# Frames loaded once by rows and turned by TensorE in an eight-core audio tower kernel

**Profile.** The page is one execution under the profiler, slowest core; times in us unless marked ns, Lnnn a source line. Parts: engine busy times, 40 slices in busy tenths (PEclk is TensorE's granted clock), DMA queues, the critical chain, the costliest instruction groups (busy, mean ns, idle before and its releaser), DMA issues.

```text
span 106.9 us, 1787 instructions; the slowest of 8 cores (102.8 to 106.9 us)
## 1 busy us (share of the span) xinstructions
PE 88.0 (82%) x616; PEld 62.7 (59%) x616; DVE 66.3 (62%) x146; ACT 57.1 (53%) x98; POOL 47.1 (44%) x59
## 2 busy tenths in 40 slices
PE   0297069878999998489999999965999999998970
PEld 0131055565663763289998996634756777576870
DVE  0000698999665894791559998987465748747230
ACT  0513249007630318692678779998598598265000
POOL 8900009501960338948555277932362255128000
PEclk9999955799999999755999999999589999999999
DMA  1979999773249999998000660577419670000231
GB/s 20 172 196 301 331 263 220 182 293 126 117 117 247 282 305 302 324 303 287 11 3 0 187 212 0 152 249 236 156 37 342 138 273 1 9 0 26 70 127 59
DMA packets 14279, 17.85 MB, mean 167 GB/s; under 512 B 1002, under 2 KB 11984, under 8 KB 14270
## 3 DMA queue, kind: packets, MB, share of 16 engines
q1 hardware_dynamic: 13166, 15.64, 48.4%
q10 hardware_dynamic: 1104, 2.10, 7.3%
HBM read 16.98 MB, written 0.75 MB: 166 GB/s over the span
## 4 chain that ended last, share of the span: by engine, by line
PE 66%; DMA 18%; SPq 4%; ACT 4%; issue 3%; DVE 2%; DVEq 0%; ACTq 0%
DMA x_stage<-in_x_turned 18%; PE acc L364 13%; PE s_bank L364 9%; PE unit_bank L559 8%; PE acc L367 6%; PE acc L448 5%; PE o_bank L497 5%; PE s_bank L367 4%; PE s_bank L485 3%; PE o_bank L364 3%; SPq L272 2%; SPq L276 1%; PE o_bank L367 1%; PE s_bank L479 1%; PE s_bank L405 1%
## 5 line engine op out<-in xcount | busy, mean ns | idle before, releaser
L364 PE MATMUL acc<-weights,acts 128*128 128x512 f32 (+4 forms) x80 | 25.3, 423 | 6.1 <-DVE weights L1067 4.3
L364 PEld LDWEIGHTS acc<-weights,acts 128*115 128x115 f32 (+3 forms) x80 | 14.7, 198 | 15.0 <-issue 11.3
L367 PE MATMUL acc<-weights,acts 128*128 128x512 f32 (+4 forms) x40 | 14.4, 408 | 0.0
L658 ACT ACTIVATE acts<-x_stage,columns 128x368 fp32r<-128x368 f32 x8 | 4.6, 594 | 11.2 <-DMA x_stage<-in_x_turned 11.2
L917 POOL TENSOR_TENSOR qkv<-qkv,cos_all 128x506 f32<-128x506 f32 (+3 forms) x5 | 6.9, 1388 | 7.3 <-DVE swapped L1114 7.3
L896 POOL TENSOR_TENSOR weights<-w_stage,weights 128x512 fp32r<-128x512 f32 x4 | 5.2, 1302 | 10.8 <-ACT weights L662 10.8
L387 PE MATMUL turn_bank<-ones 128*128 128x512 f32 x6 | 5.5, 1083 | 4.6 <-POOL ones L945 4.6
L367 PEld LDWEIGHTS acc<-weights,acts 128*115 128x115 f32 (+3 forms) x40 | 7.7, 197 | 2.1 <-DVE acts L1074 0.2
L927 POOL TENSOR_TENSOR acts<-oT,acts 128x368 fp32r<-128x368 f32 x4 | 3.6, 904 | 8.5 <-ACT acts L760 8.5
L1199 DVE TENSOR_TENSOR columns<-columns 128x16 f32<-128x16 f32 x1 | 0.2, 176 | 11.5 <-DMA gates<-in_gates 11.5
L497 PE MATMUL o_bank<-v_diag,probT 128*128 128x128 f32 x32 | 5.3, 318 | 2.3 <-DVE probT L1157 1.4
(11 more groups left out here) (160 smaller groups left out, 202.0 us busy)
## 6 DMA issues: line engine op xcount, KB each, us to landing
unit_stage<-in_ffn_units SPq DMA_DIRECT2D x3, 1024.0 KB, 6.8
w_stage<-in_ffn_units SPq DMA_DIRECT2D x3, 1024.0 KB, 7.3
row_stage<-in_ffn_units SPq DMA_DIRECT2D x2, 1024.0 KB, 11.0
w_stage<-in_W ACTq DMA_DIRECT2D x3, 512.0 KB, 11.1
x_stage<-in_Wqkv SPq DMA_DIRECT2D x3, 512.0 KB, 7.4
x_stage<-in_x_turned SPq DMA_DIRECT2D x3, 368.0 KB, 19.0
w_stage<-in_Wo SPq DMA_DIRECT2D x1, 1024.0 KB, 12.8
rows_all<-in_rows SPq DMA_DIRECT2D x1, 768.0 KB, 18.0
```

Of the source, the lines that this page charges most:

```text
L364: nc.tensor.matmul(bank, lhs, rhs, start=first and n == 0, stop=False)
L367: return nc.tensor.matmul(bank, lhs, rhs, start=False, stop=last)
```

**Old kernel.**

| | PE | DVE | ACT | POOL |
|---|---|---|---|---|
| busy us of 106.9 | 88.0 | 66.3 | 57.1 | 47.1 |
| share | 82% | 62% | 53% | 44% |

**Task.**

```python
x = x[:, :23 * 16, :].reshape(128, 23, 1024)           # 23 tokens of 16 frames x 64 features
x = layer_norm(x, g1, b1, EPS)                         # over 1024
h = einsum('bpd,dh->bph', x, W) + b                    # 1024 -> 512
h = layer_norm(h, g2, b2, EPS)
# attention, 16 heads of 32, 4 key/value groups, rope, causal within the 23 tokens
h = h + softmax(mask(rope(q) @ rope(k).T * scale)) @ v @ Wo + bo    # q, k, v from _layernorm(h)
# ffn: the weight is made from bits
soft = sigmoid(pweight) - sigmoid(nweight)             # (512, 512, 4)
weight = einsum('oin,n->oi', soft, exps * sigmoid(mask_weight)) * scale
h = h + einsum('bsi,oi->bso', _layernorm(h), weight) + bias
```

**Change tried.** The turned layout is no longer loaded. The row layout comes in four groups of two blocks, three tiles each (12 loads), and TensorE transposes each block by products with the identity into one of three PSUM banks, from which ScalarE and VectorE take the high and the low part; a bank is free again after the low part. The statistics are taken in halves, as the groups arrive. Wqkv has a buffer of its own and its load waits for nothing. The row vectors come once, as 6 KB on one partition, and are spread by three products with a row of ones; ScalarE copies them out. The ffn bias product, two units of bits and the orders of all engines move. Cut to what matters:

```diff
-X_GROUPS = [(0, 1), (1, 1), (2, 2), (4, 2), (6, 2)]
+W_GROUPS = [(0, 1), (1, 1), (2, 2), (4, 2), (6, 2)]
+X_GROUP, X_BANKS = 2, 3
...
-        w_stage, x_stage, row_stage = sb("w_stage", [P, KX * HID]), sb("x_stage", [P, KH * BLOCKS * P]), sb("row_stage", [P, NT * IN_DIM])
+        w_stage, wqkv_stage, row_stage = sb("w_stage", [P, KX * HID]), sb("wqkv_stage", [P, KH * BLOCKS * P]), sb("row_stage", [P, NT * IN_DIM])
...
+        row_line = h[0:1, :, :].rearrange("p a n -> p (a n)")
+        x_bank, row_bank = [unit_bank, o_bank, turn_bank], [s_bank[0], s_bank[1], turn_bank]
...
 sync engine
-            def load_frames(i):
-                at, n = X_GROUPS[i]
-                rows = slice(at * P, (at + n) * P)
-                sp.dma_start(x_raw[:, at:at + n, :], x_turned_in[rows].rearrange("(k p) t -> p k t", p=P)).then_inc(x_here[i], 16)
-
-            def load_rows(j):
+            def load_frames(i, j):
                 t, m = TILES[j]
-                sp.dma_start(x_rows[0:m, j, :], x_rows_in[t:t + m]).then_inc(rows_x_here[j], 16)
+                cols = slice(i * X_GROUP * P, (i + 1) * X_GROUP * P)
+                sp.dma_start(x_rows[0:m, j, cols], x_rows_in[t:t + m, cols]).then_inc(x_here[i], 16)
 
             def load_wqkv(i):
-
-                if i == 0:
-                    sp.wait_ge(x_lo_s, KX)
...
                 elif u == 2:
+                    sp.wait_ge(x_turned, KX)
                     sp.wait_ge(moments["x"], NT)
...
-                sp.dma_start(rows_all[:].rearrange("p a n -> p (a n)"), rows_in.partition_broadcast(P)).then_inc(rows_here, 16)
+                sp.dma_start(row_line, rows_in.unsqueeze(0)).then_inc(rows_here, 16)
...
+            load_frames(0, 1)
+            load_row_vectors()
+            load_gates()
             load_columns()
-            load_frames(0)
...
+            load_frames(0, 0)
+            load_frames(0, 2)
+            load_frames(1, 1)
+            load_tables()
...
             load_wqkv(0)
             load_wqkv(1)
             load_unit(0)
+            load_unit(1)
             load_wqkv(2)
             load_wo()
-            load_unit(1)
+            load_qkv_bias()
             load_unit(2)
...
 TensorE
+            def x_turn(k):
+                pe.wait_ge(ident_set, 1)
+                pe.wait_ge(x_here[k // X_GROUP], 16 * NT)
+                if k >= X_BANKS:
+                    pe.wait_ge(x_lo_s, k - X_BANKS + 1)
+                elif k == X_BANKS - 1:
+                    pe.wait_ge(rows_spread, len(ROWS))
+                for j, (t, m) in enumerate(TILES):
+                    mm = nc.tensor.transpose(x_bank[k % X_BANKS][:, t:t + m], x_rows[0:m, j, k * P:(k + 1) * P], ident[0:m, 0:m])
+                mm.then_inc(x_turned, 1)
+
+            def spread_rows():
+
+                pe.wait_ge(ones_set, 1)
+                pe.wait_ge(rows_here, 16)
+                for i in range(len(ROWS)):
+                    nc.tensor.matmul(row_bank[i][:], ones[0:1, :], row_line[:, i * HID:(i + 1) * HID], start=True, stop=True).then_inc(rows_acc, 1)
...
             def unit_product(u):
 
                 pe.wait_ge(gate_sums_s, PAIR)
+                pe.wait_ge(x_lo_s, KX)
...
             warm_up()
+            spread_rows()
+            x_turn(0)
+            x_turn(1)
+            spread_f_bias()
+            x_turn(2)
+            x_product(2, 0)
             x_product(1, 0)
             x_product(0, 0)
             x_product(0, 1)
-            x_product(2, 0)
+            x_turn(3)
+            x_turn(4)
...
+            x_product(2, 1)
+            fold_turn(0)
+            x_product(1, 5)
+            y_fold(0)
             x_product(1, 6)
-            y_fold(0)
             x_product(1, 7)
-            fold_turn(1)
             y_fold(1)
-            x_product(2, 1)
             x_product(2, 2)
             x_product(2, 3)
             x_product(2, 4)
+            fold_turn(1)
             x_product(2, 5)
-            spread_f_bias()
             x_product(2, 6)
             x_product(2, 7)
             y_fold(2)
+            unit_product(0)
             h_turn(0)
             h_turn(1)
+            unit_product(1)
             project(0)
...
 ScalarE
             def x_high(k):
                 act.wait_ge(columns_here, 16)
-                act.wait_ge(x_here[group_of(k)], 16)
-                nc.scalar.activation(x_hi[:, k, 0:TOK], x_raw[:, k, :], ACT.Copy, scale=extra[:, k, 0:1]).then_inc(x_hi_s, 1)
+                act.wait_ge(x_turned, k + 1)
+                nc.scalar.activation(x_hi[:, k, 0:TOK], x_bank[k % X_BANKS][:, 0:TOK], ACT.Copy, scale=extra[:, k, 0:1]).then_inc(x_hi_s, 1)
...
+            def rows_out(i):
+                act.wait_ge(rows_acc, i + 1)
+                nc.scalar.activation(rows_all[:, i, :], row_bank[i][:], ACT.Copy).then_inc(rows_spread, 1)
...
+            ffn_bias_out()
+            wqkv_high(0)
+            sums_out()
             fold_out(0)
-            sums_out()
-            wqkv_high(0)
-            ffn_bias_out()
+            wqkv_high(1)
+            unit_tanhs(0, 0)
+            unit_tanhs(0, 1)
             fold_out(1)
-            wqkv_high(1)
+            unit_tanhs(1, 0)
+            unit_tanhs(1, 1)
             h_normalise(0)
             h_normalise(1)
             h_high(0)
             h_high(1)
-            unit_tanhs(0, 0)
-            unit_tanhs(0, 1)
             wqkv_high(2)
...
 VectorE
+            def x_statistics(j, i):
+                m = TILES[j][1]
+                for group in range(i * KX // X_GROUP // 2, (i + 1) * KX // X_GROUP // 2):
+                    dve.wait_ge(x_here[group], 16 * NT)
+                nc.vector.bn_stats(stats[0:m, KEYS["x"], j, i, :], x_rows[0:m, j, i * HID:(i + 1) * HID]).then_inc(stats_s["x"], 1)
...
-                nc.vector.scalar_tensor_tensor(out=x_lo[:, k, 0:TOK], in0=x_raw[:, k, :], scalar=extra[:, k, 0:1],
+                nc.vector.scalar_tensor_tensor(out=x_lo[:, k, 0:TOK], in0=x_bank[k % X_BANKS][:, 0:TOK], scalar=extra[:, k, 0:1],
...
             ffn_bias()
+            gates_of_bits()
             w_low(0)
+            x_low(0)
             extra_low()
...
 GpSimd
+            constants()
             clear()
-            constants()
-            pad_early()
             w_low(1)
             w_low(3)
+            spread_tables()
             w_low(5)
...
```

More of the change, by code:

```diff
@@ L172, in audio_tower @@
         unit_total = [unit_bank[:, i * UNIT_OUT:(i + 1) * UNIT_OUT] for i in range(2)]
-        x_here, w_here = ([sem(f"{n}_here{i}") for i in range(len(X_GROUPS))] for n in ("x", "w"))
-        rows_x_here = [sem(f"rows_x_here{j}") for j in range(NT)]
+        x_here = [sem(f"x_here{i}") for i in range(KX // X_GROUP)]
+        w_here = [sem(f"w_here{i}") for i in range(len(W_GROUPS))]
+        x_turned, rows_acc, rows_spread = map(sem, ("x_turned", "rows_acc", "rows_spread"))
         wqkv_here = [sem(f"wqkv_here{i}") for i in range(WQKV_PIECES)]
@@ L208, in group_of @@
         def group_of(k):
-            return next(i for i, (at, n) in enumerate(X_GROUPS) if at <= k < at + n)
+            return next(i for i, (at, n) in enumerate(W_GROUPS) if at <= k < at + n)
         def w_split(engine, k):
@@ L325, in store_tail @@
                 sp.dma_start(out_tokens[t:t + m, cols], h[0:m, TAIL, cols]).then_inc(out_stored, 16)
+            load_frames(0, 1)
+            load_row_vectors()
+            load_gates()
             load_columns()
-            load_frames(0)
[L329 to L335, removed]
+            load_frames(0, 0)
+            load_frames(0, 2)
+            load_frames(1, 1)
+            load_tables()
+            load_frames(1, 0)
+            load_frames(1, 2)
+            load_frames(2, 1)
+            load_frames(2, 0)
+            load_frames(2, 2)
+            load_frames(3, 1)
+            load_frames(3, 0)
+            load_frames(3, 2)
             load_b()
[L337 to L340, removed]
             load_wqkv(0)
@@ L400, in y_fold @@
                 m = TILES[j][1]
+                if j == 0:
+                    pe.wait_ge(f_bias_ready, 1)
                 pe.wait_ge(y_acc, j + 1)
@@ L412, in h_turn @@
                 if j == 1:
-                    pe.wait_ge(f_bias_ready, 1)
+                    pe.wait_ge(y_short_ready, 1)
                 elif j == 2:
@@ L565, in spread_f_bias @@
                 pe.wait_ge(f_diag_ready, 1)
-                pe.wait_ge(y_short_ready, 1)
+                pe.wait_ge(rows_spread, 2)
                 nc.tensor.matmul(s_bank[1][:], ones[:], f_diag.rearrange("p k q -> p (k q)"), start=True, stop=True).then_inc(f_bias_acc, 1)
             warm_up()
+            spread_rows()
[4 more added lines that the diff above has]
+            x_product(2, 0)
             x_product(1, 0)
@@ L577, in _ @@
             x_product(0, 2)
+            x_turn(5)
+            x_turn(6)
             x_product(0, 3)
+            x_product(0, 4)
+            x_turn(7)
             x_product(1, 4)
-            x_product(0, 4)
```

(191 more changed lines are left out.)

7 lines of the change are left out of this document (2 added, 5 removed).

**Forecast.** The prediction took the kernel, where the change acts, as bound first by data, then by TensorE; 108.85 - 5 (ahead of Wqkv's first product) - 1.5 (sums moved into the gap) = 102.4 us, range 99.8 to 105.6.

**After the run.** Faster: a run takes 6.1% less time than it did.

The changed kernel takes 102.1 us (median of 11 runs, 100.9 to 109.1) against 108.4 (10 runs): ratio 0.939, 95% interval 0.935 to 0.944. In some executions the cores of one die show a lower granted clock and the time is longer; the medians include such executions, the ratios leave them out. The profiled execution took 101.5 us; its cores' spans are 96.7 to 99.7 us (102.8 to 106.9 before).

The account below looks back on a forecast made before the run.

Parts of the forecast that it names:

- Wqkv's first product comes 5 us earlier, since 2.2 MB fewer are loaded: Frames' stage to Wqkv: 2.2 of some 5.6 MB fewer moved, stage end near 36.5, first product near 41, 5 us earlier.
- the sum's own terms (12, 16.6, 5 and 2): Frames' stage: start about 12 us, 24 block products of 0.69, turns and folds 5, stalls 2; end near 36.5 us.
- The reading behind it: Before the change, a turned-frames transfer fills 18.98 us until 24.6 us, then TensorE runs block products back to back.
- the danger that the forecast named: Frames' stage: TensorE falls to half clock through added small products, 4 us for turns and spreading; slower had chance 0.04.
- The turning costs TensorE about 4 us and saves 1.5 MB: Frames' stage: eight turns of about 0.5 us each, mostly before the first block product; 1.5 MB of turned frames not loaded.
- Later work is unchanged; two sums in the gap save 1.5 us: From Wqkv on: two sums of bit units, 1 us each, fill the gap, saving about 1.5 us; later work TensorE-bound, unchanged.
- It ends slower if ScalarE's tanhs of unit 1 delay the normalisation: Ahead of the first normalisation: tanhs wait for their late load, 5 us; with half clock about 111 us; slower 0.04.

**Why the total was right and its steps were not.**

**The time** was forecast as 102.4 us, faster; it is 102.1. The gain was to be 6.5 us, 5 of them ahead of Wqkv's first product and 1.5 behind it; it is 6.3, nearly all of it behind. Two misses, 4.6 us too much ahead and 5.9 us too little behind, nearly cancel, so that the total came within 0.3 us is luck. The main cause of the gain is the stretch from Wqkv's first product to the last ffn product, which fell from 57.0 to 49.6 us by full clock and new orders. What mattered of the loads is that Wqkv has its own buffer and comes early; the bytes saved mattered little.

**"Wqkv's first product comes 5 us earlier, since 2.2 MB fewer are loaded."** This step failed. It came 0.4 us earlier (median of the cores, 44.7 to 44.3), which one execution of each kernel does not even resolve. Three things were off. The frames' stage was to start its products at 12 us; it did at 13.4 (median), behind the third turn and the ffn bias product, which took 1.9 us at half clock. From there to the last fold it takes 27.3 us: the 24 block products at 0.69 are 16.6, as in the sum, and the turns, folds and stalls are 10.7 where the sum had 7. And the sum's own terms (12, 16.6, 5 and 2) give 35.6 us, not the 36.5 written; the last fold ended at 40.9. The reading behind it was also too simple: while the transfer of turned frames filled the chain of waits before, TensorE already ran eight of the 24 block products (core 2), so fewer bytes could not take the whole transfer away.

Between 16 and 25 us TensorE stood up to 3.6 us for the third group of frames. Up to the last fold the cores ran at half clock for about 7 us (median), and for 3.5 in the kernel before: the danger that the forecast named, half clock through the small products, came here in part. From the start of the last turn to the last fold TensorE needs 15.2 us of nearly uninterrupted work, of which 14 block products are 9.7 (0.69 each). With the last 1 MB of W issued 3.2 us later the stage ended 1.7 us earlier and the kernel took 100.6 us. So the bytes counted where they stood in front of the frames. The Trainium skill, "DMA: Bandwidth & Descriptors", section "Queues, rings and completion order", says that a DMA engine takes turns between queues that hold work; by that rule W on ScalarE's queue slows the frames on the sync engine's, and the run with W held back agrees.

**"The turning costs TensorE about 4 us and saves 1.5 MB."** The cost was near (4.2 us in all, 0.5 us a block at full clock, up to 0.85 at half), but the exchange is nearly even: with the turned frames loaded again and no turning, but Wqkv's buffer and the new orders kept, the kernel took 102.05 us.

**"Later work is unchanged; two sums in the gap save 1.5 us."** This step was too small by 5.9 us: the stretch from Wqkv's first product to the last ffn product fell by 7.4 us, 57.0 to 49.6. (Behind it 0.5 us is lost, 3.8 us instead of 3.3.) It has two parts that the runs show:

- *Clock, 2.5 us.* Before, TensorE was under half busy for 3 to 4 us ahead of Wqkv's product, and seven of eight cores then ran at the lower level (granted clock 0.67 over 8.7 us on one core). Eight useless products in that gap made the kernel before 1.4% faster (106.4 against 108.0 us) and the stretch 54.5 us. Taking the two sums out of the changed kernel's gap brought half clock back on seven of eight cores, and 106.9 us. The Trainium skill, "TensorE: Matmul & The Clock Gate", section "HAM oscillation — how this bites in real kernels", says that a pause between bursts of products lets the clock fall to half and the next burst starts slow; these two runs agree, though the stretch here was no full pause (1.75 busy us of 3.80). The forecast named half clock only as a danger of the change; it was a cost of the kernel before. Two cores before, among them the slowest, also fell to half clock behind two waits in attention, which costs about 1 us more there; in the changed kernel none did.
- *Orders, 4.9 us.* 2.0 us are the two sums themselves, moved ahead of Wqkv's product. Another 2.1 are idle time of TensorE (3.1 us before, of it 1.4 for the transposed probabilities and 0.9 for the turned heads; 1.0 after). The rest, 0.8, is closer packing, which wasn't split further. With the changed loads and the orders of before the kernel took 109.1 us (four runs, 108.4 to 111.4), no faster than before.

**What the loads did** is to make these orders possible. With Wqkv's load held until the frames' last split, all else changed, the time was 109.7 us: ScalarE waited 6.2 us for Wqkv ahead of the folds (core 3), while the stretch behind kept its 49.6 us. Neither half shows a gain alone (109.1 and 109.7 us); together they bring 6.3 us, and still do with the turned frames loaded again (102.05 us).

**"It ends slower if ScalarE's tanhs of unit 1 delay the normalisation."** They ended at 41.88 us and the normalisation began at 41.99 (core 3), when its operands were ready (41.95): the early load left no wait. With Wqkv's load held this rival came true in kind: ScalarE waited 2.17 us for the bits of the first unit.

**What to carry to other kernels.**

Before a stage boundary count TensorE's busy time, not only its waits: here a gap with 1.75 busy us of 3.80 (core 1), mostly small turns, stood ahead of 3 to 7 us at half clock on seven of eight cores, and moving real work into the gap pays twice. A test costs one run: fill the gap with products that nobody uses, and if the kernel gets faster, the clock is what it loses. When a load is moved earlier, look at which in-order queue it lets you reorder; the load alone may bring nothing, and a small load behind large ones (34.5 KB of tables, 3 us of wait) can cost more than 1.5 MB of extra bytes (about 1 us).

**What the runs showed of the hardware.**

- Eight extra products (128 x 512) shortened a kernel by 1.6 us (108.0 to 106.4).
- The same gap ahead of Wqkv's product (1.7 busy us of 3.8 on most cores) was followed by half clock on seven cores and not on the eighth, in one and the same execution.
- A core's mean clock over the whole run hides such a loss: core 1 before had 0.951 over its 104.6 us, with 0.67 over the 8.7 us behind the gap.
- Adding 1.5 MB to the first 25 us cost about 1 us of stage (42.1 against 40.9), issuing 1 MB of another operand 3.2 us later gained 1.7 (39.2): order among queues mattered more than the sum of the bytes.
